# Second channel of a long convolution as three sums on pairs of chunks, with the shared sum at the head of each group

**Profile.** The page is one execution under the profiler, slowest core; times in us unless marked ns, Lnnn a source line. Parts: engine busy times, 40 slices in busy tenths (PEclk is TensorE's granted clock), DMA queues, the critical chain, the costliest instruction groups (busy, mean ns, idle before and its releaser), DMA issues.

```text
span 622.8 us, 10520 instructions
## 1 busy us (share of the span) xinstructions
PE 593.9 (95%) x3675; PEld 492.3 (79%) x3675; DVE 526.0 (84%) x932; ACT 156.0 (25%) x304; POOL 204.8 (33%) x114
## 2 busy tenths in 40 slices
PE   0699999999999999999999999999999999999996
PEld 0478888888888888888888888888888888888884
DVE  7895987899798988889878997989878998777875
ACT  4123322142202422213221431124222132222010
POOL 2250335313632135333253136421253332222334
PEclk9999999999999999999999999999999999999998
DMA  6477757787977777787777788767678877775943
GB/s 216 148 259 270 271 174 253 299 315 318 334 288 263 268 266 298 312 337 276 265 266 267 299 317 335 270 265 267 265 301 325 327 269 267 269 275 233 376 148 136
DMA packets 35940, 169.80 MB, mean 273 GB/s; under 512 B 5842, under 2 KB 6866, under 8 KB 23762
## 3 DMA queue, kind: packets, MB, share of 16 engines
q1 hardware_dynamic: 35922, 169.56, 72.3%
HBM read 135.40 MB, written 34.14 MB: 272 GB/s over the span
## 4 chain that ended last, share of the span: by engine, by line
PE 91%; DVE 6%; POOL 1%; issue 0%; DMA 0%; ACT 0%; DVEq 0%
PE y L956 66%; PE bank_t L970 9%; PE bias_p L1013 5%; PE bias_p L1015 5%; PE bank_s L921 2%; PE bank_s L1000 2%; PE bank_t L979 1%; PE bank_t L989 1%; DVE cx L516 1%; POOL ph_lo L318 1%; DVE ph L533 1%; DVE ph_int L531 1%; DVE mask L823 0%; DVE cx L510 0%; POOL ph L321 0%
## 5 line engine op out<-in xcount | busy, mean ns | idle before, releaser
L956 PE MATMUL y<-u_hi,toe 128*128 128x512 f32 (+3 forms) x1536 | 413.2, 345 | 0.9 <-DMA toe<-filters 0.9
L956 PEld LDWEIGHTS y<-u_hi,toe 128*128 128x128 f32 x1536 | 270.0, 189 | 27.2 <-DMA toe<-filters 1.3
L332 POOL TENSOR_TENSOR zs<-zs,xs 128x1024 f32<-128x1024 f32 x62 | 149.4, 2410 | 382.1 <-DVE zs L757 371.8
L956 PE MATMUL y<-u_lo,toe 128*128 128x512 f32 (+3 forms) x768 | 264.8, 353 | 0.0
L956 PEld LDWEIGHTS y<-u_lo,toe 128*128 128x128 f32 x768 | 144.8, 189 | 16.2
L699 DVE TENSOR_TENSOR zs<-y,mask 128x512 f32<-128x512 f32 x128 | 87.8, 687 | 71.8 <-PE y L956 71.8
L689 DVE TENSOR_TENSOR u_lo<-us,u_hi 128x2048 fp32r<-128x2048 f32 x32 | 76.4, 2387 | 0.0
L757 DVE TENSOR_TENSOR zs<-zs,bias_p 128x1024 f32<-128x1024 f32 x62 | 75.4, 1216 | 1.1
L748 DVE TENSOR_TENSOR zs<-zs,bank_s 128x1024 f32<-128x1024 f32 x62 | 74.9, 1209 | 0.5 <-PE bank_s L1000 0.5
L734 DVE TENSOR_TENSOR weight<-kept,rsum 128x256 f32<-128x256 f32 x31 | 73.6, 2375 | 1.1
L462 ACT ACTIVATE escore<-token,neg_max 128x64 f32<-128x64 f32 x62 | 21.2, 343 | 196.9 <-DVE neg_max L717 196.9
(11 more groups left out here) (131 smaller groups left out, 391.4 us busy)
## 6 DMA issues: line engine op xcount, KB each, us to landing
toe<-filters SPq DMA_DIRECT2D x63, 1024.0 KB, 7.3
us<-in_x_rev SPq DMA_DIRECT2D x32, 1024.0 KB, 13.7
xs<-in_x SPq DMA_DIRECT2D x32, 1024.0 KB, 11.9
out_dram<-zs SPq DMA_DIRECT2D x31, 1024.0 KB, 10.3
out_dram<-zs SPq DMA_DIRECT2D x2, 512.0 KB, 2.7
ebt<-in_expert_bias SPq DMA_DIRECT2D x1, 512.0 KB, 5.2
filters<-k_parts SPq DMA_DIRECT2D x32, 16.0 KB, 1.5
toe<-filters SPq DMA_DIRECT2D x1, 512.0 KB, 5.2
```

Source lines behind the costliest of these rows:

```text
L332: nc.gpsimd.tensor_tensor(zs[k % 4][:, cs, :, :], zs[k % 4][:, cs, :, :], xs[k % 2][:, cs, :, :], ALU.add).then_inc(final, 1)
L956: ins = nc.tensor.matmul(y[j][:, lo:hi, :], toe[slot][:, part, d * P:(d + 1) * P], u[:, lo - d:hi - d, j, :], start=(n == 0), stop=(n == l ...
```

**Starting point.**

- time, median of 3: 624.55 us (624.22 to 624.65)
- the profiled execution: time, span: 624.58 us, 622.8 us
- PE busy: 593.9 us (95%)
- DVE busy: 526.0 us (84%)
- POOL busy, ACT busy: 204.8 us (33%), 156.0 us (25%)
- DMA: 169.80 MB, mean 273 GB/s
- chain that ended last: PE 91%, DVE 6%, POOL 1%

**Computes.**

```python
K = 2.0 * jnp.einsum('hn,hnl->hl', Ct, jnp.exp(P)).real
...
y = jnp.fft.irfft(uf * kf[None], n=n)[..., :Lq]
y = y + u * D[:, None]
mask = (jnp.arange(Lq)[None, :] < length[:, None]).astype(u.dtype)
return y * mask[:, None, :]
...
scores = jax.nn.softmax(logits, axis=-1)
topk_w, topk_idx = jax.lax.top_k(scores, K_TOP)
w_sum = topk_w.sum(axis=-1, keepdims=True)
...
bias_mix = jnp.einsum('te,eh->th', w_dense, expert_bias)
out = flat * w_sum + bias_mix
```

**Patch.** For groups 1 to 30 the second channel is computed in another form (groups 0 and 31 and all first channels stay as they were). The chunks are taken in pairs. A shared sum M convolves the sum of the even and odd input chunks with the even tiles of the filter. The odd output chunks are M plus the even inputs convolved with the filter's difference tiles; the even output chunks are -M plus the odd inputs convolved with difference tiles, with the sign turned in the mask. Each of the three sums has 12 matmuls over four output chunks (`terms`), where the two halves before had 12 and 24. M opens the group on TensorE; ScalarE copies it with its sign turned into the other half of the PSUM tile, and the two other sums add onto it. The paired input is added by GpSimd, and split by ScalarE and VectorE, in the group before. The filter in DRAM grows from 16 to 34 blocks of 64 per row: behind the filter and a gap lies the filter's difference with itself two blocks earlier, for which VectorE makes one product more per table. The 512-column tiles of M are loaded by two DMAs of their own.

```diff
+NK = 2 * NA + 2
+ROW = P + NK * NI
...
+        difference = bass.AP(filters.tensor, filters.offset + 1 + P + L, [[2 * ROW, H], [1, P], [ROW, 2], [1, L]])
+        even_tiles = bass.AP(filters.tensor, filters.offset + 1,
+                             [[2 * ROW, H], [ROW, 2], [1, P], [2 * P, HALF], [1, P]])
...
+            def load_tiles(g, k):
+                if not (isinstance(g, int) and g < 2):
+
+                    sp.wait_ge(conv_half, 4 * g - 6)
+                sp.wait_ge(filter_written, 16 * g + 16)
+                sp.dma_start(toe[k % 2][:, :, :].bitcast(F32), toeplitz[2 * g]).then_inc(toe_loaded[k % 2], 16)
+                if paired(g):
+                    if not (isinstance(g, int) and g < 3):
+                        sp.wait_ge(middle_done, g - 2)
+                    for part in range(2):
+                        sp.dma_start(toe_f[k % 2][:, part, :, :].bitcast(F32), even_tiles[2 * g + 1][part])\
+                          .then_inc(f_loaded[k % 2], 16)
+                if not (isinstance(g, int) and g < 2):
+                    sp.wait_ge(conv_half, 4 * g - 4)
+                sp.dma_start(toe_g[k % 2][:, :, :].bitcast(F32), (difference if paired(g) else toeplitz)[2 * g + 1])\
+                  .then_inc(g_loaded[k % 2], 16)
...
+            def add_pairs(g, it, k):
+
+                pool.wait_ge(u_loaded[k % 2], 32 * it + 16 * (k // 2) + 16)
+                if not (isinstance(g, int) and g < 2):
+                    pool.wait_ge(s_lo_ready, g - 1)
+                nc.gpsimd.tensor_tensor(pairs[:, :, :], us[k % 2][:, 0::2, 1, :], us[k % 2][:, 1::2, 1, :],
+                                        ALU.add).then_inc(s_ready, 1)
...
+                if paired(g + 1):
+                    add_pairs(g + 1, it + (k + 1) // UNROLL, (k + 1) % UNROLL)
+                if there(g - 2):
                     residual(g - 2, it, k - 2, 1)
...
+            def split_pairs(g):
+
+                act.wait_ge(s_ready, g)
+                if not (isinstance(g, int) and g == 1):
+                    act.wait_ge(middle_done, g - 1)
+                nc.scalar.activation(s_hi[:, :, :], pairs[:, :, :], ACT.Copy).then_inc(s_hi_ready, 1)
+
+            def copy_middle(g):
+
+                act.wait_ge(middle_done, g)
+                act.wait_ge(z_half, 4 * g)
+                nc.scalar.activation(y[1][:, 0:HALF, :], y[1][:, HALF:NC, :], ACT.Copy, scale=-1.0)\
+                  .then_inc(copied, 1)
...
+                if paired(g):
+                    copy_middle(g)
...
+                if differences:
+
+                    dve.wait_ge(done, STEPS * nb + 10)
+                    nc.vector.tensor_tensor(tab_w[:, c0:c1, NA + 4:NK + 2], tab_w[:, c0:c1, 2:2 + NA],
+                                            tab_w[:, c0:c1, 0:NA], ALU.subtract).then_inc(done, 1)
...
+            def split_pairs(g):
+
+                dve.wait_ge(s_hi_ready, g)
+                nc.vector.tensor_tensor(s_lo[:, :, :], pairs[:, :, :], s_hi[:, :, :].bitcast(F32), ALU.subtract)\
+                  .then_inc(s_lo_ready, 1)
+
+            def masked_odds(g, k):
+
+                dve.wait_ge(conv_half, 4 * g + 3)
+                nc.vector.tensor_tensor(zs[k][:, 1::2, 1, :], y[1][:, HALF:NC, :], mask[:, 1::2, :], ALU.mult)\
+                  .then_inc(z_half, 1)
+
+            def masked_evens(g, k):
+
+                dve.wait_ge(conv_half, 4 * g + 4)
+                nc.vector.scalar_tensor_tensor(zs[k][:, 0::2, 1, :], y[1][:, 0:HALF, :], -1.0, mask[:, 0::2, :],
+                                               ALU.mult, ALU.mult).then_inc(z_half, 1)
...
                 if there(g - 1):
                     weigh(g - 1)
-                masked(g, it, k, 1, 0)
+                if paired(g):
+                    masked_odds(g, k)
+                else:
+                    masked(g, it, k, 1, 0)
                 if there(g + 2):
                     add_skip(g + 2)
+                if paired(g + 1):
+                    split_pairs(g + 1)
                 if tables_next and k == 0:
                     reduce_phases(it + 1, 0, HB, *steady, steps=(0, 1))
                 if tables_next and k == 1:
                     reduce_phases(it + 1, 0, HB, *steady, steps=(2, 3, 4))
-                masked(g, it, k, 1, 1)
+                if paired(g):
+                    masked_evens(g, k)
+                else:
+                    masked(g, it, k, 1, 1)
...
+            def terms(first, into, tile, hi, lo):
+
+
+                work = [(d, p) for d in range(HALF) for p in range(3)]
+                for n, (d, p) in enumerate(work):
+                    part, moving = ((0, hi), (0, lo), (1, hi))[p]
+                    ins = nc.tensor.matmul(into[:, d:HALF, :], tile(part, d), moving[:, 0:HALF - d, :],
+                                           start=first and n == 0, stop=n == len(work) - 1,
+                                           skip_group_check=not first)
+                return ins
+
+            def middle(g, it, k):
+
+                pe.wait_ge(f_loaded[k % 2], 64 * it + 32 * ((k + 1) // 2))
+                pe.wait_ge(s_lo_ready, g)
+                pe.wait_ge(z_half, 4 * g if isinstance(g, int) and g == 1 else 4 * g - 1)
+                terms(True, y[1][:, HALF:NC, :], lambda part, d: toe_f[k % 2][:, part, d, :], s_hi, s_lo)\
+                  .then_inc(middle_done, 1)
+
+            def odds(g, it, k):
+
+                pe.wait_ge(g_loaded[k % 2], 32 * it + 16 * (k // 2) + 16)
+                pe.wait_ge(copied, g)
+                terms(False, y[1][:, HALF:NC, :], lambda part, d: toe_g[k % 2][:, part, (2 * d + 1) * P:(2 * d + 2) * P],
+                      u_hi[k % 2][:, 0::2, 1, :], u_lo[k % 2][:, 0::2, 1, :]).then_inc(conv_half, 1)
+
+            def evens(g, k):
+
+                terms(False, y[1][:, 0:HALF, :], lambda part, d: toe_g[k % 2][:, part, 2 * d * P:(2 * d + 1) * P],
+                      u_hi[k % 2][:, 1::2, 1, :], u_lo[k % 2][:, 1::2, 1, :]).then_inc(conv_half, 1)
...
                 nc.tensor.matmul(y[1][:, 0:HALF, :], ones[:, :], u_hi[0][:, 0:2, :, :], start=True, stop=True)
 
             def group(g, it, k):
+                if paired(g):
+                    middle(g, it, k)
                 convolve(g, it, k, 0, 0)
                 if isinstance(g, int) and g == 0:
                     filters_of(1, 0, 1)
...
                     tokens(g - 1)
                 if there(g - 2):
                     bias(g - 2, 1)
-                convolve(g, it, k, 1, 0)
+                if paired(g):
+                    odds(g, it, k)
+                else:
+                    convolve(g, it, k, 1, 0)
                 if there(g + 2):
                     filters_of(g + 2, it, k + 2)
-                convolve(g, it, k, 1, 1)
+                if paired(g):
+                    evens(g, k)
+                else:
+                    convolve(g, it, k, 1, 1)
```

More of the change, by code:

```diff
@@ L43 @@
 NJ = NI + 2 * NA
-ROW = P + L
+NK = 2 * NA + 2
+ROW = P + NK * NI
+STEPS = 11
 ROUND = 1.5 * 2.0 ** 23
@@ L84, in build @@
         u_lo = [sb(f"u_lo{i}", [P, NC, 2, B], F32R) for i in range(2)]
-        toe = [sb(f"toe{i}", [P, 2, L], F32R) for i in range(4)]
+        toe = [sb(f"toe{i}", [P, 2, L], F32R) for i in range(2)]
+        toe_f = [sb(f"toe_f{i}", [P, 2, HALF, P], F32R) for i in range(2)]
+        toe_g = [sb(f"toe_g{i}", [P, 2, L], F32R) for i in range(2)]
+        pairs = sb("pairs", [P, HALF, B])
+        s_hi = sb("s_hi", [P, HALF, B], F32R)
+        s_lo = sb("s_lo", [P, HALF, B], F32R)
         zs = [sb(f"zs{i}", [P, NC, 2, B]) for i in range(4)]
@@ L112, in build @@
         dsk = sb("dsk", [P, H])
+        dsk_in = sb("dsk_in", [NK, H])
+        sign = sb("sign", [NK, 1])
         st = sb("st", [P, NJ])
@@ L132, in build @@
         tab_v = sb("tab_v", [P, HB, NI])
-        tab_w = sb("tab_w", [P, HB, NA])
-        k_parts = sb("k_parts", [NA, 2, 2, NI], F32R)
+        tab_w = sb("tab_w", [P, HB, NK + 2])
+        k_parts = sb("k_parts", [NK, 2, 2, NI], F32R)
         zeros = sb("zeros", [H * 2, P])
@@ L145, in build @@
         wsum_p = bank_s[:, 0:256]
-        filter_p = bank_s[0:NA, 256:384]
+        filter_p = bank_s[0:NK, 256:384]
         last_logit_p = (y[0][:, 0, :], bank_t[:, 0:128])
@@ L155, in build @@
         first_loaded = [sem(f"first_loaded{i}") for i in range(2)]
-        toe_loaded = [sem(f"toe_loaded{i}") for i in range(4)]
+        toe_loaded = [sem(f"toe_loaded{i}") for i in range(2)]
+        f_loaded = [sem(f"f_loaded{i}") for i in range(2)]
+        g_loaded = [sem(f"g_loaded{i}") for i in range(2)]
+        s_ready = sem("s_ready")
+        s_hi_ready = sem("s_hi_ready")
+        s_lo_ready = sem("s_lo_ready")
+        middle_done = sem("middle_done")
+        copied = sem("copied")
+        skip_step = sem("skip_step")
         out_stored = [sem(f"out_stored{i}") for i in range(4)]
@@ L222, in there, with paired @@
             return 0 <= g < G if isinstance(g, int) else True
+        def paired(g):
```

(89 more changed lines are left out.)

**Predicted.** TensorE was taken to set the pace, at 18.2 us a group. To 624.5 us came 32 us for the loop through VectorE and 17 us for tables, 674 us, taken as 670 for overlap at instruction borders; range 645 to 690.

**After the run.** Slower: a run takes 15.9% more time than it did.

The changed kernel takes 724.09 us (median of 4, 722.02 to 724.72) against 624.51 us: 1.159 times the time of before, 95% interval 1.157 to 1.161. The forecast direction was right, the size was not: 99.6 us were lost where about 46 were forecast, and 724 lies outside the forecast range of 645 to 690 us.

A forecast was written before the change was run, and what follows sets the result against it.

The forecast's parts named there:

- wait in an ordinary group, net of the shorter convolution: Next group's first convolution on TensorE starts at 333.6 instead of 332.5: 1.1 us lost in about 29 groups, 32 us.
- groups with tables, on top: Every fourth group, seven times, loses about 2.5 us more because table work precedes VectorE's chain: 17 us.
- The saving on TensorE: Second channel's convolution: three sums take 6.06 us instead of 6.83, 0.8 us saved in each of 30 groups, about 23 us.
- The loop itself: TensorE, done at 329.6, waits 2 us for the paired input's low part, which VectorE has ready at 331.6.
- The table term: VectorE's table products, 1.98 us and five of about 0.28 us, precede the chain; 0.76 us of idle absorbs part.
- The forecast's way to the other side: New pair sum shifts GpSimd's overlap, weight product shrinks by about 2 us, loop opens, 603 us remain; faster given 0.07.

**Why the direction was right and the size was not.**

The changed kernel took 724.1 us; the forecast was 670, between 645 and 690. The main cause of the loss is a loop through VectorE's fixed order. The shared sum stands at the head of a group and needs two things that VectorE makes late in the group before: the mask of the odd chunks, which frees the PSUM, and the low part of the paired input. Both stand behind the selection of the experts. VectorE's run from the end of the first channel to that low part takes 7.3 us without a wait. TensorE has only about 5.6 us of matmuls (318.8 to 324.4 in an ordinary group) to put beside it since the second channel was shortened there and its third sum moved ahead, so it waits 0.67 us for the expert weights and 1.01 us for the low part. The numbers that show the cause: moving 12 matmuls to the head of the group in the kernel before, with no work added, cost 25.6 us (624.5 to 650.1 us); making one product of that VectorE run 1.9 us shorter in the changed kernel, by a wait on GpSimd, gave back 57.7 us (724.1 to 666.4 us), clock included.

Each term of the forecast beside what was measured; it added 1.1 us in each ordinary group and 2.5 us in each group with tables. The group lengths 19.40, 19.91 and 22.91 us are those of the run with unread matmuls in TensorE's waits, where the granted clock stayed at 1.00:

| term | forecast | measured |
|---|---|---|
| wait in an ordinary group, net of the shorter convolution | 1.1 us x 29 = 32 us | 19.40 - 18.2 = 1.2 us x 29 = 35 us |
| groups with tables, on top | 2.5 us x 7 = 17 us | 22.91 - 19.40 = 3.5 us x 7 = 25 us |
| groups behind the tables, on top | none | 19.91 - 19.40 = 0.5 us x 7 = 4 us |
| the first two groups | none | about 9 us |
| TensorE's clock | none | 724.1 - 695.9 = 28 us |
| sum | 49 us | 101 us, measured 99.6 us |

- The saving on TensorE, forecast at 0.8 us a group if nothing waited, was right: a sum of 12 matmuls takes 1.94 us, and with GpSimd's residual (its addition of the input) kept off the product that makes the expert weights (the weight product), the groups without a wait come down to 17.3 us from 18.2 us.
- The loop itself, TensorE waiting for the low part that VectorE makes behind the selection, was right to 0.1 us per ordinary group.
- The step that failed is the sum's silence on the clock. It priced TensorE's waits and held its matmuls at the speed of before. But behind those two short waits, the only idle time of an ordinary group, the mean granted clock of some groups was 0.92 instead of 1.00: for a stretch at the head of such a group matmuls ran at 1.2 instead of 2.4 GHz (granted clock 0.50), and the group was 1.5 us longer (20.97 against 19.44 us). With unread matmuls in the waits and all dependencies kept, the granted clock stayed at 1.00 and the time fell by 28.2 us to 695.9 us. That is still 6 us above the range, so the clock is the largest missing term but not the only one. The Trainium skill, "TensorE: Matmul & The Clock Gate", section "HAM oscillation", prices a stretch of low clock at half its length; the trace agrees: a mean clock of 0.92 over 20.97 us is 0.08 x 20.97 = 1.7 us of full speed missing, and 1.5 us were lost.
- The table term was too small by 1 us in each of seven groups: a small product of VectorE took 1.38 us instead of 0.28 us while GpSimd's new pair sum ran, and 0.28 us again in the run that moved the shared sum, where the two no longer met. In the group behind, the low part took 1.28 us instead of 0.67 us. The Trainium skill, "SBUF — State Buffer", section "Who interferes with whom", has a VectorE instruction with two SBUF inputs contend with a GpSimd instruction that reads SBUF. The trace agrees: the weight product fell from 2,353 to 492 ns once the residual no longer ran beside it.
- The start was left out of the sum: the first shared sum waited 5.0 us, and the group ahead of it ended about 4.3 us later than before (46.4 against 42.1 us). Part of this is clock too, beyond the 28 us: the granted clock was 0.50 from 32.3 to 36.3 us and from 51.4 to 57.2 us, where the kernel before had 1.00 from 30.2 to 59.3 us. No run took that apart.
- The forecast's way to the other side, 603 us once the weight product shrinks, was too simple. That product did shrink when the residual was delayed, and the time was 666.4 us: the residual then ran beside a step of VectorE's work on the tables, which grew from 0.56 to 2.65 us (it reads one SBUF tile, so the sentence on two inputs does not cover it). Moving the shared sum 5 us later in the group gave 671.7 us, and TensorE waited for another late product of VectorE, 26.4 us in all for the low part of the expert weights. In both runs VectorE's run still outlasts TensorE's stretch beside it.
- Loads were not the cause: the packets nearly doubled, but TensorE's matmuls waited 3.2 us for loads in the whole span. Of the 71 us that remain without those 28 us, the order alone accounts for 25.6 us at the lengths of before; the rest was not split further between the shorter stretch on TensorE and VectorE's added products.

**What to carry to other kernels.**

Where two engines work through fixed orders, cutting or moving work on the busier one takes cover away from the other: add up both engines' work between the two semaphores that close the loop, not over the whole group. When a wait of TensorE is priced, ask what the clock does behind it, and take the price from a group of the trace with a lowered clock. Before removing one contended instruction, look for what will run beside the other engine in its place.

**What the runs showed of the hardware.**

TensorE was busy for 17.7 of 19.4 us and waited no longer than about 1 us at a time in an ordinary group of the changed kernel, and yet its granted clock fell in some of the following groups to a mean of 0.92; with unread matmuls in these waits, and 0.16 to 0.32 us of idle time left ahead of most transposes of the expert weights, it stayed at 1.00 in four groups in a row. And two VectorE instructions of quite different length, 0.28 and 0.56 us alone, grew to 1.38 and 2.65 us beside a GpSimd instruction: what counted was how much of that instruction was left when they began (1.2 us and 2.2 us by the timelines).
